# A two-layer graph network: order of the drain between its passes, and moments summed in one operation

### What does this kernel compute?

```
h   = relu(layernorm(x))
hs  = h @ w.T ; rh = edge_attr @ w_r.T                     # 50000 x 128, 25000 x 128
e   = leaky_relu(hs[src]@a0 + hs[dst]@a1 + rh@a2)
al  = softmax of e over the edges of one dst                # dst is sorted
agg = segment_sum(al[:, None] * (hs[src] + rh), dst)
x1  = x + relu(where(deg > 0, agg + hs @ loop_w, hs))

h1  = relu(layernorm(x1))
W   = ssp(ssp(edge_attr @ w1.T + b1) @ w2.T + b2)           # ssp = softplus - log 2
out = x1 + segment_sum(h1[src] @ fc1_w.T * W, dst)
```

### What was edited?

The banks of a group's sums alternate between the two pairs from group 45 on, where it was from 46. In step 51 VectorE scales group 46 between the selections of group 48 and of group 49, and reads the counts there; both were in step 52. The bias rows are split after the last rows are made, in step 53 instead of 52. In `moments` the sums of both halves' variances and of their means are one operation into one tile. The number of node buffers, 4, gets a name (left out below).

```diff
+    SPARED = PAIRED - 1
...
-        msum = sb("msum", [P, 2, LT])
+        both = sb("both", [P, 2, LT, 2])
...
         def sum_banks(g):
-            return TB if g >= PAIRED and (g - PAIRED) % 2 == 0 else CB
+            return TB if g >= SPARED and (g - SPARED) % 2 == 0 else CB
...
-                wait(pe, s_at, tiles_to(g) if g < PAIRED else tiles_to(g - 1))
+                wait(pe, s_at, tiles_to(g) if g < SPARED else tiles_to(g - 1))
...
             def guess_rstd(g, first, moments, ln_done, guessed, lo, hi):
-                act.wait_ge(moments, 5 * (k + 1))
+                act.wait_ge(moments, 4 * (k + 1))
...
             def moments(g, first, stat, counted, steps_done, lo, hi):
+                pairs = stats[:, b, lo:hi, :].rearrange("p t (h s) -> p t h s", h=2)
                 v.tensor_tensor(dif, mean_e, mean_o, ALU.subtract).then_inc(steps_done, 1)
-                v.tensor_tensor(var, stats[:, b, lo:hi, 2], stats[:, b, lo:hi, 5], ALU.add).then_inc(steps_done, 1)
-                v.tensor_tensor(msum[:, b, lo:hi], mean_e, mean_o, ALU.add).then_inc(steps_done, 1)
-                dve.wait_ge(steps_done, 5 * k + 1)
+                v.tensor_tensor(both[:, b, lo:hi, :], pairs[:, :, 0, 1:3], pairs[:, :, 1, 1:3], ALU.add).then_inc(steps_done, 1)
+                dve.wait_ge(steps_done, 4 * k + 1)
                 v.tensor_tensor(dif, dif, dif, ALU.mult).then_inc(steps_done, 1)
-                dve.wait_ge(steps_done, 5 * k + 4)
-                v.scalar_tensor_tensor(out=var, in0=var, scalar=4.0 / D, in1=dif,
+                dve.wait_ge(steps_done, 4 * k + 3)
+                v.scalar_tensor_tensor(out=var, in0=both[:, b, lo:hi, 1], scalar=4.0 / D, in1=dif,
                                        op0=ALU.mult, op1=ALU.add).then_inc(steps_done, 1)
...
-                v.scalar_tensor_tensor(out=nmr[:, b, lo:hi], in0=msum[:, b, lo:hi], scalar=-0.5,
+                v.scalar_tensor_tensor(out=nmr[:, b, lo:hi], in0=both[:, b, lo:hi, 0], scalar=-0.5,
...
             for c in range(FIRST, END):
                 before, after = summed_at.get(c - 1, ()), summed_at.get(c + 1, ())
+                if c == END - 2:
+                    before = before[1:]
                 for g in before[0:1]:
                     weights(g)
...
                 for g in before[1:]:
                     weights(g)
-                    if c == END - 2:
-                        read_counts(0, INDEXED, CB[0], COUNT0)
                     invert(g)
                     take_shares(g)
                     finish_x1(g)
...
-                for g in after:
+                for g in after[0:1]:
+                    select(g)
+                if c == END - 3:
+                    for g in summed_at[c][0:1]:
+                        weights(g)
+                        read_counts(0, INDEXED, CB[0], COUNT0)
+                        invert(g)
+                        take_shares(g)
+                        finish_x1(g)
+                for g in after[1:]:
                     select(g)
...
                 if c == END - 2:
                     find_x1_rows(0, INDEXED)
+                if c == END - 1:
                     split_bias()
```

More of the change, by code:

```diff
@@ L27 @@
 XS = 4
+XN = 4
 LEAD = 8
@@ L211, in gnn_kernel @@
         eab = sa("eab", [P, 2, ET, D])
-        xn = sa("xn", [P, 4, NT, D])
+        xn = sa("xn", [P, XN, NT, D])
         snorm = sa("snorm", [P, ET, D])
@@ L293, in gnn_kernel @@
         s_tabs = sem("run_tables_stored")
-        x_in = sems("nodes_loaded", 4)
-        x1_out = sems("nodes_stored", 4)
+        x_in = sems("nodes_loaded", XN)
+        x1_out = sems("nodes_stored", XN)
         ea_in = sems("edge_attr_loaded", 2)
@@ L392, in gnn_kernel @@
         LAST_PRODUCT = products(GE - 1, 1)
-        STORED = [32 * len(range(q, GN, 4)) for q in range(4)]
+        STORED = [32 * len(range(q, GN, XN)) for q in range(XN)]
         block = ctx.enter_context(nc.Block())
@@ L435, in load_nodes @@
                 if g < GN:
-                    q, m = g % 4, g // 4
+                    q, m = g % XN, g // XN
                     wait(sp, x1_out[q], 32 * m)
@@ L511, in store_nodes @@
                     g = node_at[c]
-                    q, start = g % 4, g * NG
+                    q, start = g % XN, g * NG
                     sp.wait_ge(s_x1, 2 * (g + 1))
@@ L516, in store_nodes @@
                         start = LAST_NODE
-                        for c in range(4):
-                            wait(sp, x1_out[c], STORED[c] - (32 if c == q else 0))
+                        for r in range(XN):
+                            wait(sp, x1_out[r], STORED[r] - (32 if r == q else 0))
                     for to in (x1_nodes, out):
@@ L545, in _ @@
                     load_nodes(node_at[c - 1] + 4)
-            for q in range(4):
+            for q in range(XN):
                 sp.wait_ge(x1_out[q], STORED[q])
@@ L937, in normalize_nodes @@
                     for t in range(4 * half, 4 * half + 4):
-                        act.activation(nnorm[:, t, :], xn[:, g % 4, t, :], ACT.Identity,
+                        act.activation(nnorm[:, t, :], xn[:, g % XN, t, :], ACT.Identity,
                                        bias=nmr[:, b, t:t + 1], scale=rstd[:, b, t:t + 1]).then_inc(s_nn, 1)
@@ L1226, in node_stats @@
                     g = node_at[c]
-                    dve.wait_ge(x_in[g % 4], 16 * (g // 4 + 1))
+                    dve.wait_ge(x_in[g % XN], 16 * (g // XN + 1))
                     for t in range(NT):
-                        v.bn_stats(stats[:, c % 2, t, :], xn[:, g % 4, t, :]).then_inc(s_stat, 1)
+                        v.bn_stats(stats[:, c % 2, t, :], xn[:, g % XN, t, :]).then_inc(s_stat, 1)
             def src_stats(g):
@@ L1260, in combine @@
                     dve.wait_ge(s_nh, 2 * g + half + 1)
-                    rows = xn[:, g % 4, 4 * half:4 * half + 4, :].rearrange("p t d -> p (t d)")
+                    rows = xn[:, g % XN, 4 * half:4 * half + 4, :].rearrange("p t d -> p (t d)")
                     v.scalar_tensor_tensor(out=rows, in0=NB[:, :], scalar=0.0, in1=rows,
```

### What did one profiled run look like?

The page is one execution under the profiler, slowest core; times in us unless marked ns, Lnnn a source line. Parts: engine busy times, 40 slices in busy tenths (PEclk is TensorE's granted clock), DMA queues, the critical chain, the costliest instruction groups (busy, mean ns, idle before and its releaser), DMA issues.

```text
span 1136.9 us, 21547 instructions
## 1 busy us (share of the span) xinstructions
PE 814.3 (72%) x5377; PEld 665.1 (59%) x5377; DVE 923.6 (81%) x3881; ACT 787.5 (69%) x2095; POOL 768.9 (68%) x810
## 2 busy tenths in 40 slices
PE   3688788887787878778864777777677776666660
PEld 2577777777676777777752555445455554454450
DVE  6779999998989999999875899877777686766650
ACT  2899989998899989999831676555555554555540
POOL 7777777776767666765002777777777777777774
PEclk9999999999999999999985898987878788878875
DMA  5577978887878888887643434333233323332210
GB/s 165 188 275 256 290 264 284 268 276 256 292 209 284 282 272 261 279 284 258 219 143 88 109 104 118 102 101 102 83 103 101 101 85 99 94 86 85 78 51 27
DMA packets 138728, 199.56 MB, mean 176 GB/s; under 512 B 23890, under 2 KB 94679, under 8 KB 138608
## 3 DMA queue, kind: packets, MB, share of 16 engines
q1 hardware_dynamic: 113392, 149.31, 40.1%
q0 software_dynamic: 25216, 48.88, 15.1%
HBM read 110.50 MB, written 90.42 MB: 177 GB/s over the span
## 4 chain that ended last, share of the span: by engine, by line
DVE 30%; POOL 26%; issue 15%; ACT 13%; PE 9%; DMA 4%; SPq 2%; POOLq 0%; ACTq 0%; DVEq 0%
POOL out_x L639 13%; POOL x1s L632 12%; ACT nnorm L938 4%; DVE stats L1229 3%; PE bank L691 3%; DVE mg L1378 3%; DMA out_x<-xn 3%; DVE sel L1347 3%; ACT snorm L948 2%; DVE xn L1262 2%; ACT hT L976 2%; PE bank L815 2%; DVE stats L1235 2%; ACT mg L986 1%; DVE stats L1241 1%
## 5 line engine op out<-in xcount | busy, mean ns | idle before, releaser
L632 POOL DMA_INDIRECT x1s<-x_rows,gx x197 | 195.1, 991 | 143.8 <-DMA x_rows<-xdst 84.0
L602 POOL DMA_INDIRECT xs<-in_x,gsrc x197 | 187.1, 950 | 93.0 <-issue 54.0
L639 POOL DMA_INDIRECT out_x<-xdst,sidx x197 | 195.2, 991 | 60.0 <-issue 58.8
L608 POOL DMA_INDIRECT xdst<-in_x,gdst x197 | 188.4, 957 | 60.0 <-issue 60.0
L938 ACT ACTIVATE nnorm<-xn,nmr,rstd 128x128 f32<-128x128 f32 x392 | 161.1, 482 | 4.6 <-DVE nmr L1221 4.6
L896 PEld LDWEIGHTS bank<-msg,same 128*128 128x128 f32 x394 | 73.9, 223 | 121.0 <-issue 111.1
L737 PE MATMUL bank<-src_w,hT 128*128 128x128 f32 x784 | 112.0, 288 | 42.2 <-DVE xn L1262 31.0
L896 PE MATMUL bank<-msg,same 128*128 128x128 f32 x394 | 95.4, 329 | 58.5 <-ACT msg L1066 35.1
L737 PEld LDWEIGHTS bank<-src_w,hT 128*128 128x128 f32 x784 | 98.9, 198 | 47.8 <-ACT hT L976 37.4
L976 ACT ACTIVATE hT<-bank 128x512 f32<-128x512 f32 (+1 forms) x198 | 111.0, 583 | 18.8 <-PE bank L691 16.7
L815 PE MATMUL bank<-mg,sel 128*128 128x129 f32 x394 | 89.6, 311 | 41.8 <-DVE mg L1378 28.3
(11 more groups left out here) (197 smaller groups left out, 2318.1 us busy)
## 6 DMA issues: line engine op xcount, KB each, us to landing
xn<-in_x SPq DMA_DIRECT2D x49, 512.0 KB, 3.6
x_rows<-xn SPq DMA_DIRECT2D x49, 512.0 KB
out_x<-xn SPq DMA_DIRECT2D x49, 512.0 KB
edge_attr_transposed<-eaT SPq DMA_DIRECT2D x49, 256.0 KB
drow<-mirrored_dst SPq DMA_DIRECT2D x98, 128.0 KB
x_rows<-xdst SPq DMA_DIRECT2D x49, 256.0 KB
eaT<-edge_attr_transposed SPq DMA_DIRECT2D x49, 256.0 KB
eab<-in_edge_attr SPq DMA_DIRECT2D x48, 256.0 KB
```

The lines of the kernel that those rows point to most:

```text
L602: pool.indirect_dma_start(xs[:, b, t, :], None, x, bass.IndirectOffsetOnAxis(gsrc[:, k:k + 1], 0)).then_inc(got_src[b], 16)
L608: pool.indirect_dma_start(xdst[:, k, :], None, x, bass.IndirectOffsetOnAxis(gdst[:, k:k + 1], 0)).then_inc(got_dst[b], 16)
L632: pool.indirect_dma_start(x1s[:, r, t, :], None, x1_rows, bass.IndirectOffsetOnAxis(gx1[:, k:k + 1], 0)).then_inc(got_x1[r], 16)
L639: pool.indirect_dma_start(out, bass.IndirectOffsetOnAxis(sidx[:, k:k + 1], 0), xdst[:, k, :], None, bounds_check=N - 1, oob_is_err=False). ...
```

### How long did it take before?

| | us |
|---|---|
| median of 3 runs | 1141.27 (1139.62 to 1142.55) |
| the profiled execution | 1139.0 |
| its span | 1136.9 |
| VectorE (DVE) busy | 923.6 (81%) |
| TensorE (PE) busy | 814.3 (72%) |
| ScalarE (ACT) busy | 787.5 (69%) |
| GpSimd (POOL) busy | 768.9 (68%) |

### Did it help?

The edit saved 0.58% of the run time.

| | before | changed |
|---|---|---|
| median, us | 1139.96 (1135.49 to 1142.55, 5 runs) | 1133.21 (1132.51 to 1135.1, 5 runs) |
| the profiled execution's span | 1136.9 | 1132.8 |
| first selection of group 45 | 583.81 | 583.12 |
| weights of group 48 | 611.24 | 605.15 |
| GpSimd's first gather of the second pass | 616.40 | 610.31 |

The ratio is 0.9942 (95% interval 0.992 to 0.9963), so the change takes 4 to 9 us off, 6.75 us by the medians. In the two profiles GpSimd's first gather comes 6.09 us sooner, and 5.40 us of that arise in the 30 us ahead of it, the drain.

What follows compares the result with a forecast made beforehand. GpSimd's indirect transfers, one after another, bound the second pass, so time saved in the drain before them comes through. Drain 4.7 plus moments 2 gives 6.7 us off 1141.27: 1134.6 us, range 1130.5 to 1138.5.

Steps and rivals of the forecast that it cites:

- Shares between two selections, bias rows last: Drain: group 46's shares fill VectorE's idle time, bias split follows the last rows; group 48's weights start 4.7 us sooner.
- The swap of the bank pairs: Drain: the earlier bank swap gives group 45 almost nothing, since TensorE's next work waits on scores.
- The moments: First-pass moments: two operations become one, 0.08 us saved a step, in about half of 50 steps: 2 us.
- The prediction's way to a slower kernel: Second pass: the 394 indirect transfers stretch by 2%, 10 us more, so about 1145 us; slower had chance 0.05.

### Why was the prediction right, and where a step of it was not?

The prediction said 1134.6 us, with a range of 1130.5 to 1138.5; the changed kernel took 1133.21 us where the kernel before took 1139.96, a ratio of 0.9942 (0.992 to 0.9963).

**The main cause is the drain, and its order.** The drain is the end of the first pass, in which no new work starts and the last groups of edges, 45 to 49, are finished: VectorE builds their selections, TensorE sums with them, ScalarE carries the last sum of a tile to the next, and VectorE scales the sums into shares and makes the new rows. GpSimd's first gather of the second pass waits for the last stored edge rows, and from there on GpSimd issues one indirect transfer about every 1.3 us to its last. The time from the first selection of group 45 to that first gather fell from 32.59 to 27.19 us, 5.40 us. With the drain's order changed alone, and the moments left as they were, it was 27.20 us, and the kernel took 0.9954 (0.9932 to 0.9975) of the time before, 5.2 us less (2.8 to 7.7).

**Shares between two selections, bias rows last: forecast 4.7 us, measured 4.64.** From group 48's selection to the first gather the profiles show 18.79 us before and 14.15 after. The prediction had VectorE's scaling of group 46 moved into an idle stretch, its bias rows off the path, and TensorE's products of group 48 about 1.8 us sooner, ready at about the same moment as VectorE; the products start 4.31 us after group 48's first selection instead of 6.06, 1.75 us sooner, and VectorE then waits 0.37 us for the last carry. With only the shares put back behind both selections, TensorE waited 2.14 us for them again and 1.90 us came back; with only the bias rows put back, 2.30 us came back and not the 2.6 us that they take, because they fill the 0.37 us that VectorE waits there in the changed kernel. Two engines meet at that place: TensorE and ScalarE come last in the changed kernel, and VectorE when either change is undone, with the shares put back by only 0.27 us.

**The swap of the bank pairs: forecast almost nothing, measured 0.8 us.** This is the step that failed. With group 45's sums in the other pair of banks, its first product no longer waits for the shares of group 44. The prediction said that this wins nothing, since TensorE's next work, transposes of scores, waits on scores. That it waits is right: the transposes start 2.93 us after group 45's first selection with the swap, and 3.07 us with the swap alone undone. But the second product of group 45 needs ScalarE's carry of the first. With the swap undone the first product ran just ahead of the transposes and the second started 3.67 us after the first selection; with the first product and its carry done during the wait, it started after 3.15 us, 0.52 us sooner. The other 0.3 us go with TensorE's clock, which in this execution had not yet fallen in the second product: it took 0.48 us instead of 0.77. With the swap alone undone, the stretch grew from 27.19 to 28.01 us, all of it ahead of group 48; in three other kernels with the swap, where the second product took 0.64 us, the part ahead of group 48 was only 0.5 to 0.6 us shorter than with the swap undone. An operation that is done during a wait can shorten what follows the wait, even if the wait itself stays.

**The moments: forecast 2 us, measured 1.5 us with an interval that holds zero.** The new moments alone, in the kernel before, gave a ratio of 0.9987 (0.9972 to 1.0003). The prediction counted 0.08 us a step and half of the steps on the chain. The traces show 0.07 us by the medians (0.67 to 0.60). The Trainium skill, in "Vector Engine (DVE) Microarchitecture Reference", section "Measured stream behaviour on trn2", has about 75 ns an instruction and 1.04 ns a column; an estimate from that page is 75 ns saved for one instruction fewer over the same columns, and the traces' 0.07 us agree. Half of the steps was near: the chain of waits in the trace of the kernel before passes these sums in 23 of the 51 steps, and 23 times 0.07 us is 1.6 us. That such time counts shows when work is added: four more sums a step, 0.4 us, 20 us over the 51 steps, made the kernel about 15 us slower than the changed one, about three quarters of what was added. This is not the price of removed work: added time can bring onto the chain steps that were not on it, and the granted clock of that first pass was 0.96 instead of 0.99. So it is shown that time at this place counts, and not shown that the new moments save more than nothing: the interval of the 1.5 us holds zero.

**The second pass did not stretch.** The prediction's way to a slower kernel was that the 394 indirect transfers would take 2% longer. From the first to the last they take 509.16 us before and 511.13 in the changed kernel's profiled execution, but 509.0 to 509.9 in six variants, the one with the new moments alone among them (509.21).

The parts are in keeping with the total: 4.64 and 0.76 us in the drain by the profiles, and about 1.5 us in the moments, make 6.9 us, against 6.75 by the medians, with 4 to 9 us by the interval. That the forecast 6.7 us came so near 6.75 is partly luck: the bank swap gave 0.8 us more than forecast, and the moments may have given about 0.5 us less. The time itself was 1.4 us from the forecast mostly because the median of the kernel before came out 1.3 us lower over all its runs than the one from which the prediction started.

### What carries over to other kernels?

Where one queue issues its transfers one after another to the end, as GpSimd's did here over 509 to 511 us, time saved ahead of its first transfer can come through in full (5.4 us in the drain, and 5.2 us of the kernel's time with the drain changed alone): look there for the idle time of one engine that another's wait explains, move independent work into it, and put what nobody waits for behind the last store. Follow both engines to the place where they meet, since the gain ends at the later one. And price a small operation by how often the chain passes it: following the chain through the trace counts that (23 of 51 steps here), and adding copies of the operation gives a larger signal than taking one away (15 us against 1.5), though it can overstate what a removal gives.

### What did the hardware show that was not expected?

In the drain TensorE runs at its lower level. Windows of the changed kernel, and below them of the kernel with the bias rows put back: 12 us ahead of the first selection of group 45, 3.3 us from there, and the 26.7 us that follow; the number ahead of the DMA share is the granted clock.

```profile
571.12:583.12 12.00, 8.80 (x69) 7.69 (x67) 7.71 (x29) 5.53 (x20) 0.00 (x0) 1.00 0.62 219
583.12:586.42 3.30, 0.86 (x6) 0.67 (x6) 3.18 (x14) 0.26 (x1) 0.00 (x0) 1.00 0.64 201
586.42:613.12 26.70, 13.62 (x38) 8.39 (x36) 20.11 (x80) 4.16 (x16) 2.20 (x3) 0.50 0.30 86
```

```profile
583.79:587.09 3.30, 1.18 (x5) 0.83 (x5) 3.19 (x14) 0.26 (x1) 0.00 (x0) 0.53 0.63 205
```

The clock falls from 1.00 (2.4 GHz) to 0.50 (1.2 GHz) as TensorE's busy time drops from 8.80 of 12 us to 0.86 of 3.3, and a product of two passes takes 0.77 us where it took 0.49. The Trainium skill, in "TensorE: Matmul & The Clock Gate", section "What's actually happening", has these two levels, the lower one as the default and after idle time; the trace agrees on the levels, and here the lower one was granted while TensorE was busy 13.62 of 26.70 us. Where the fall comes differs between executions of the same instructions: in the second kernel it had come in the 3.3 us already (0.53), the first product of group 45 took 0.80 us instead of 0.49, and the drain was 0.31 us longer ahead of group 48. So this stretch, one order of instructions on VectorE and TensorE, took 13.04 and 13.05 us in two executions and 13.28 to 13.35 in three others.
